# Local attention regrouped into three PSUM banks a head, with its projection, rotation, inverses and output product in a new order

**Profiler page.** The page is one execution under the profiler, slowest core; times in us unless marked ns, Lnnn a source line. Parts: engine busy times, 40 slices in busy tenths (PEclk is TensorE's granted clock), DMA queues, the critical chain, the costliest instruction groups (busy, mean ns, idle before and its releaser), DMA issues.

```text
span 1870.6 us, 25222 instructions
## 1 busy us (share of the span) xinstructions
PE 1743.7 (93%) x7078; PEld 1203.6 (64%) x7078; DVE 1309.9 (70%) x1562; ACT 938.5 (50%) x1262; POOL 651.3 (35%) x546
## 2 busy tenths in 40 slices
PE   6999999999999799999999999988979899978998
PEld 3666666666646577777767775654557487467586
DVE  4687787878778799999999996376476311666212
ACT  4222222222218699999999995363355233345232
POOL 3111111111104466666666664000225133426042
PEclk8999999999998899999999999999979899969899
DMA  5576766767564745544555551001110221110021
GB/s 179 150 176 176 178 175 173 179 174 178 142 171 130 253 150 156 164 156 155 158 164 154 157 159 57 3 1 57 74 46 1 85 78 41 55 44 1 17 90 51
DMA packets 160376, 220.26 MB, mean 118 GB/s; under 512 B 14192, under 2 KB 84208, under 8 KB 159152
## 3 DMA queue, kind: packets, MB, share of 16 engines
q1 hardware_dynamic: 160304, 219.38, 40.3%
HBM read 144.74 MB, written 72.35 MB: 116 GB/s over the span
## 4 chain that ended last, share of the span: by engine, by line
PE 69%; issue 15%; DVE 9%; ACT 3%; POOL 3%; DMA 2%; DVEq 0%; SPq 0%; POOLq 0%; ACTq 0%
PE out L557 20%; PE out L625 7%; PE scores L613 6%; PE out L626 6%; PE scores L614 6%; PE scores L578 5%; PE scores L700 2%; PE out L940 2%; PE scores L924 1%; PE scores L940 1%; ACT q_hi_twice L961 1%; DVE p_lo_ring L1353 1%; DVE cross_max L1329 1%; POOL c_v_hi_lo L1776 1%; DMA k_one_ring<-k_kept 1%
## 5 line engine op out<-in xcount | busy, mean ns | idle before, releaser
L1329 DVE TENSOR_REDUCE cross_max<-scores 128x1024 f32 (+1 forms) x272 | 318.8, 1219 | 101.0 <-PE scores L578 101.0
L1353 DVE TENSOR_TENSOR p_lo_ring<-scores,p_hi_ring 128x1024 fp32r<-128x1024 f32 x272 | 330.8, 1216 | 18.6 <-ACT scores L1047 18.0
L1046 ACT ACTIVATE p_hi_ring<-scores 128x1024 fp32r<-128x1024 f32 x272 | 279.3, 1027 | 55.0 <-PE scores L614 50.9
L1047 ACT ACTIVATE scores<-scores 128x1024 f32<-128x1024 f32 x272 | 277.6, 1021 | 0.0
L613 PE MATMUL scores<-q_hi_twice,k_ring 128*128 128x512 f32 x544 | 229.0, 421 | 13.5 <-DMA k_one_ring<-k_kept 11.9
L625 PE MATMUL out<-p_hi_ring,v_ring 128*128 128x512 f32 x544 | 230.7, 424 | 6.4 <-DVE p_lo_ring L1353 6.4
L1672 POOL TENSOR_TENSOR den_last<-den_last,p_lo_ring 128x512 f32<-128x512 f32 x128 | 166.2, 1299 | 154.3 <-DVE p_lo_ring L1353 153.8
L614 PE MATMUL scores<-q_lo_shift,k_one_ring 65*128 65x512 f32 x544 | 217.6, 400 | 0.0
L1644 POOL TENSOR_TENSOR ctx_lo<-probs,ctx_hi 128x512 fp32r<-128x512 f32 x64 | 83.6, 1308 | 379.1 <-ACT ctx_hi L961 379.1
L626 PE MATMUL out<-p_lo_ring,v_ring 128*128 128x512 f32 x544 | 215.5, 396 | 0.0
L1669 POOL TENSOR_TENSOR den_last<-den_last,p_hi_ring 128x512 f32<-128x512 f32 x128 | 165.6, 1294 | 23.2 <-ACT p_hi_ring L1046 7.0
(11 more groups left out here) (282 smaller groups left out, 3088.4 us busy)
## 6 DMA issues: line engine op xcount, KB each, us to landing
v_kept<-out_acc SPq DMA_DIRECT2D x68, 512.0 KB, 3.4
k_ring<-k_kept SPq DMA_DIRECT2D x136, 256.0 KB, 3.0
v_ring<-v_kept SPq DMA_DIRECT2D x136, 256.0 KB, 2.7
k_kept<-probs_hi SPq DMA_DIRECT2D x136, 128.0 KB, 2.3
k_kept<-probs_lo SPq DMA_DIRECT2D x136, 128.0 KB, 2.2
k_one_ring<-k_kept SPq DMA_DIRECT2D x136, 128.0 KB, 3.2
ffn_ring<-wffn SPq DMA_DIRECT2D x22, 768.0 KB, 4.4
probs<-ctx_t SPq DMA_DIRECT2D x64, 256.0 KB, 4.2
```

The lines of the kernel that those rows point to most:

```text
L1046: nc.scalar.activation(PHR[:, k, :, :], SP[k][:], ACT.Exp, scale=SCALE_A).then_inc(e_hi, 1)
L1047: nc.scalar.activation(SP[k][:], SP[k][:], ACT.Exp, scale=SCALE_A).then_inc(e_done, 1)
L1329: nc.vector.tensor_reduce(CMX[:, 2 * p:2 * p + 2, qt, at].rearrange("p h c -> p (h c)"), SP[j % 3][:], AX_X, ALU.max).then_inc(ap_used, 1)
L1353: tt(PLR[:, k, :, :], SP[k][:], PHR[:, k, :, :], ALU.subtract).then_inc(pl_done, 1)
```

**Timings so far.**

| | before |
|---|---|
| measured median, us | 1869.65 |
| the profiled execution's own time, us | 1872.42 |
| span of the profile, us | 1870.6 |
| mean granted TensorE clock | 0.951 |
| TensorE busy | 1743.7 us (93%) |
| VectorE busy | 1309.9 us (70%) |
| ScalarE busy | 938.5 us (50%) |
| GpSimd busy | 651.3 us (35%) |

**Reference program.**

```python
def _layer(x, wqkv, qs, ksc, wo, lg, lb, w1, b1, w2, b2):
    h = shift_token(x)
    q, k, v = jnp.split(h @ wqkv, 3, axis=-1)      # 8 heads of 64
    q, k, v = (to_heads(q), to_heads(k), to_heads(v))
    q = l2norm(q) * qs
    k = l2norm(k) * ksc
    q, k = rotary_xpos(q, k)                       # q*cos*scale + rotate_half(q)*sin*scale
    o = local_attention(q, k, v)                   # 8.0 * q.k, mask, softmax, times v
    x = x + o.transpose(0, 2, 1, 3).reshape(b, n, INNER) @ wo
    ...                                            # shift, layer norm, gelu-gated feed-forward
mask = (i < j) | (i > j + WINDOW) | (j == -1)      # WINDOW = 256
for l in range(2):
    x = _layer(x, wqkv[l], ...)
```

**Change tried.** The scores of a head lie in three PSUM banks, so that two heads have six banks and the outputs the other two. All heads' maxima come first, from keys and queries of 64 rows, with three reductions a head (the last over two banks at once); the rows of negated maxima go through the output banks, two heads at a time. ScalarE's two exponentials take a head's 1152 columns each, the second in place. The value operand becomes values, ones and low values, so that the denominators come out of the value products; VectorE inverts them in halves of 256 columns, GpSimd multiplies. The rotation is made on unscaled projections, and the norm is multiplied afterwards; GpSimd makes the sine part, its addition and the low part of the values. The second copy of the queries is a DMA. The output product goes pair by pair, also in the two attentions before, and the reciprocals of the latent attention are halved too.

```diff
...
-        Vc = sb(st, "c_v_hi_lo", [P, 1, NT, H, 2 * DH], F32R)
+        Vc = sb(st, "c_v_hi_one_lo", [P, NT, H, 3 * DH], F32R)
...
+        ALL = st.enter_context(nc.psum_tensor("banks", [P, 8, N], F32))
+        SP = [ALL[:, 2 * t:2 * t + 2, :] for t in range(3)]
+        OB2 = ALL[:, 6:8, :]
...
+        def local_banks(h):
+            unit = (h + 1) % 2
+            return ALL[:, 3 * unit:3 * unit + 3, :]
+        def local_tile(banks, t):
+            cols = queries_of(t, True)
+            a = 2 * P if t == 3 else 0
+            return banks[:, min(t, 2), a:a + cols.stop - cols.start]
+        def local_keys(banks, qt):
+            keys = keys_of(qt, True)
+            a = P if qt == 1 else 0
+            return banks[:, max(qt - 1, 0), a:a + keys.stop - keys.start]
+        def probs_at(h, low):
+            a = (2 * (h % 2) + low) * LOCAL
+            return PHL[:, a:a + LOCAL].rearrange("p (b n) -> p b n", b=3)
...
+                for p in range(PAIRS):
+                    sp.wait_ge(tr_act, 2 * PAIRS * l + PAIRS + p + 1)
+                    for h in (2 * p, 2 * p + 1):
+                        r = DH * (h % 2)
+                        sp.dma_start(QD[DH - r:P - r, h, :].bitcast(F32),
+                                     QD[r:r + DH, h, :].bitcast(F32)).then_inc(q_twice[p], 16)
...
             def out_product(w, o, n, ready):
-                for d in range(KT):
-                    for x in range(n):
-                        if d == 0:
-                            ready(x)
+                for x in range(n):
+                    ready(x)
+                    for d in range(KT):
                         last = mm(S[d][:], w[:, x, d * P:(d + 1) * P], o[:, x, :], start=(x == 0), stop=(x == n - 1))
-                    last.then_inc(out_ready, 1)
+                        if x == n - 1:
+                            last.then_inc(out_ready, 1)
...
+                def values_product(t):
+                    bank = S[t % 3]
+                    if t < 3:
+                        pe.wait_ge(rot_cos, l * QK + QT + t + 1)
+                    else:
+                        pe.wait_ge(v_whole, l * QT + 1)
+                    for k in range(KT):
+                        last = mm(bank, shifted[k][:, t * P:(t + 1) * P], wqkv_s[:, k, 2 * D:3 * D], start=(k == 0), stop=(k == KT - 1))
+                    last.then_inc(qkv_ready, 1)
...
+                def local_maxima(h):
+                    banks, rows = local_banks(h), slice(h % 2 * DH, h % 2 * DH + DH)
+                    local_wait(h)
+                    if h == 0:
+                        pe.wait_ge(tr_act, l * (2 * PAIRS) + 2 * PAIRS)
+                        pe.wait_ge(tr_dve, l * (2 * PAIRS) + PAIRS + 2)
+                    if h == 1:
+                        pe.wait_ge(v_whole, l * QT + QT)
+                    for qt in range(QT):
+                        mm(local_keys(banks, qt), QD[rows, h, qt * P:(qt + 1) * P], T1c[rows, h, keys_of(qt, True)],
+                           start=(qt != 1), stop=False)
+                    for qt in range(QT):
+                        dst = local_keys(banks, qt)
+                        if qt >= FAR:
+                            mm(dst[:, 0:P], idR[:], upper[:], start=False, stop=False)
+                        last = mm(dst[:, min(qt, FAR) * P:(min(qt, FAR) + 1) * P], idR[:], lower[:], start=False, stop=(qt > 0))
+                    last.then_inc(c_max, 1)
...
+                def local_scores(h):
+                    banks = local_banks(h)
+                    local_wait(H + h)
+                    if h % 2 == 0:
+                        pe.wait_ge(c_row, l * PAIRS + h // 2 + 1)
+                        pe.wait_ge(t2c_in[h // 2], l * 32 + 32)
+                        pe.wait_ge(q_twice[h // 2], l * 32 + 32)
+                    for t in range(NT):
+                        dst, keys, cols = local_tile(banks, t), slice(t * P, (t + 1) * P), queries_of(t, True)
+                        mm(dst, T1c[:, h, keys], QD[:, h, cols], start=(t != 3), stop=False)
+                        mm(dst[:, 0:P], idR[:], upper[:], start=False, stop=False)
+                        if t + FAR < QT:
+                            mm(dst[:, FAR * P:(FAR + 1) * P], idR[:], lower[:], start=False, stop=False)
+                        last = mm(dst, T2c[0:DH + 1, h, keys], Q2[0:DH + 1, h, cols], start=False, stop=(t != 2))
+                    last.then_inc(c_scores, 1)
+                def local_values(h):
+                    bank = OB2[:, h % 2, :]
+                    pe.wait_ge(c_free, l * (2 * H) + H + h + 1)
+                    if h >= 2:
+                        pe.wait_ge(c_den, l * H + h - 1)
+                        pe.wait_ge(c_o, l * H + h - 1)
+                    if h == 0:
+                        pe.wait_ge(c_row, l * PAIRS + PAIRS)
+                        pe.wait_ge(v_ones, l + 1)
+                        pe.wait_ge(v_low, l * QT + QT)
+                    for t in (1, 0, 2, 3):
+                        cols = queries_of(t, True)
+                        hi, lo, v = local_tile(probs_at(h, 0), t), local_tile(probs_at(h, 1), t), Vc[:, t, h, :]
+                        for part in (slice(0, P), slice(P, 3 * P)) if t == 0 else (slice(0, cols.stop - cols.start),):
+                            mm(bank[:, cols][:, part], v[:, 0:2 * DH], hi[:, part], start=(t == 1), stop=False)
+                        mm(bank[0:DH, cols], v[:, 2 * DH:3 * DH], hi, start=False, stop=False)
+                        last = mm(bank[:, cols], v[:, 0:2 * DH], lo, start=False, stop=(t == NT - 1))
+                    last.then_inc(c_pv, 1)
+                for i in range(QK):
...
+                transposed_keys()
+                values_product(0)
+                values_product(1)
+                transposed_queries()
+                values_product(2)
+                values_product(3)
+                local_maxima(0)
+                for p in range(3):
+                    local_maxima(2 * p + 1)
+                    local_maxima(2 * p + 2)
+                    local_rows(p)
+                local_maxima(7)
+                local_scores(0)
+                local_rows(3)
+                local_scores(1)
+                for h in range(H):
+                    local_values(h)
+                    if h + 2 < H:
+                        local_scores(h + 2)
                 pe.wait_ge(woc_in, l * 16 + 16)
-                out_product(woc_s, O, PAIRS, lambda p: pe.wait_ge(o_norm, l * H + H + 2 * p + 2))
+                out_product(woc_s, O, PAIRS, lambda p: pe.wait_ge(o_norm, 2 * (l * PAIRS + p) + 2))
...
                 def values_part(t):
                     act.wait_ge(qkv_ready, l * (3 * QT) + QK + t + 1)
-                    values_hi(S[t % NT], Vc, 0, t).then_inc(qkv_act, 1)
+                    if t == 0:
+                        act.wait_ge(rot_added, l * QK + QK)
+                    copy(Vc[:, t, :, 0:DH], S[t % 3].rearrange("p (h d) -> p h d", h=H)).then_inc(qkv_act, 1)
+                    copy(PF[:, t, :], S[t % 3]).then_inc(v_whole, 1)
                 def transposed_hi(n):
                     act.wait_ge(tr_ready, l * (2 * PAIRS) + n + 1)
                     bk, p = TB[n % NT], n % PAIRS
-                    (keys_hi(bk, T1c, 2 * p, 2 * p + 1) if n < PAIRS else queries_hi(bk, p)).then_inc(tr_act, 1)
-                for i in range(QK):
+                    keys_hi(bk, T1c if n < PAIRS else QD, 2 * p, 2 * p + 1).then_inc(tr_act, 1)
+                def slot_out(i):
                     act.wait_ge(qkv_ready, l * (3 * QT) + i + 1)
                     if i >= 2:
+                        act.wait_ge(rot_sin, l * QK + i - 1)
+                    copy(PF[:, i % 2, :], S[i % NT]).then_inc(qkv_act, 1)
+                    if i >= 2:
                         act.wait_ge(ss_ready, l * QK + i - 1)
-                    nc.scalar.activation([RC, AL][i % 2][:], S[i % NT][:], ACT.Square).then_inc(sq_ready, 1)
-                    copy(O[:, slot(i), :], S[i % NT][:]).then_inc(qkv_act, 1)
-                    if i == QT:
-                        root(0)
+                    act.wait_ge(qkv_act, l * (3 * QT) + i + 1)
+                    nc.scalar.activation(SQ[:, i % 2, :], PF[:, i % 2, :], ACT.Square).then_inc(sq_ready, 1)
+                for i in range(QT):
+                    slot_out(i)
+                root(0)
+                for i in range(QT, QK):
+                    slot_out(i)
+                transposed_hi(0)
                 root(1)
-                for t in (0, 1):
-                    values_part(t)
-                for n in range(PAIRS):
+                for n in range(1, PAIRS):
                     transposed_hi(n)
-                for t in (2, 3):
-                    values_part(t)
+                values_part(0)
+                values_part(1)
                 for n in range(PAIRS, 2 * PAIRS):
                     transposed_hi(n)
-                attention(STEP_C + l * H, SCALE_C, True, l * H + H)
+                values_part(2)
```

(202 more changed lines are left out.)

292 lines of the change are left out of this document (39 added, 253 removed).

**After the run.** Run time went down by 4.3%.

The changed kernel takes 1794.04 us (median of four runs, 1782.47 to 1796.03) against 1870.64: a ratio of 0.9566, 95% interval 0.953 to 0.9602. The profiled execution is its fastest one (1782.47 us, span 1779.9, mean granted clock 0.970), so its stages give back more than the medians' difference of 77 us. The granted clock is the share of full speed that TensorE was given in a stretch: 1.00 is 2.4 GHz, 0.50 is 1.2 GHz.

What follows compares the result with a forecast made beforehand. In the local-attention layers no engine was the limit by itself; work waited in turn. 30 us a layer, 60 in two, plus latent gains, less some 3 for GpSimd: 1869.7 less 64 to 66; likeliest 1804 us, range 1788 to 1824.

Steps and rivals of the forecast that it cites:

- 30 us a layer: Each of the two local-attention layers: projection 9 us less, attention 13 less, tail 8 less; 60 us in two.
- 63 us now, 50 after: Local attention, eight heads a layer: with the new order, heads limited by VectorE, 13 us less.
- 3.75 us a head: Local attention on VectorE: split 1.37, half a reciprocal 1.69, output copy 0.69; with gaps 3.9 us.
- About 14 us of maxima, a fill of 6: Start of the local attention: maxima of 1152 columns a head, near 1.5 us each, then a fill before the eight heads.
- 62 to 53, 9 us less: Layer projection: norm off the path, half the query copies gone, TensorE the limit with twelve products and transposes.
- The transposes were overpriced at 12 us: Layer projection: about 12 us of transposes on TensorE, counted with twelve products of 3.43 us as 53 us.
- GpSimd may fall behind, 3 us off the gain: Projection: GpSimd gets the rotation's addition and may fall behind TensorE; some 3 us taken off the gain.
- 9 us less, of which I keep 8: Layer tail: 10.3 us of output product runs by pairs while the last pair's inverse, about 5 us, is made.
- 4.5 in the latent attention: Latent attention's end: the last reciprocal and its scaling, 5 us, now lie beside the output product; 4.5 us.
- The forecast's bounds of the tail: First layer: from 1449.8 to 1472.2 denominators, inverses and 13.7 us of output product follow each other.
- Halved reciprocals smooth the latent loop by perhaps 2: Latent attention loop: reciprocals cut into halves smooth it, a gain of perhaps 2 us.
- The feed-forward part stays: Feed-forward part, along with the cross attention and the projections of context: no change in time.

Runs made afterwards that it cites:

- a second set: The changed kernel run once more with no edit, beside the follow-up runs: 1791.59 us, 0.9574 of the kernel before.

**Why the prediction was right, and which terms were off.**

The forecast was 1804 us, 1788 to 1824, faster; the kernel measured 1794.04 against 1870.64, and 1791.59 in a second set. The fastest execution, 1782.47, lies below that range. The main cause is that TensorE, which is busy for nearly all of the two layers' stages, has less to do and waits less there: 76 of the 90.7 us between the two profiled spans. In the local attention (33 us saved in two layers) its busy time in the first layer fell from 57.8 to 47.3 us and its idle time from 6.5 to 1.8, above all because five small products a head are gone. In the projection (27 us) a wait of 6.9 us fell to 1.3 in the first layer, and sixteen products that only keep TensorE warm went. In the tail (16 us) the output product starts earlier. The latent attention gave 11 us. The sum of the forecast had 30 us a layer and 6.5 in the latent attention; measured were 36.5 to 39.7 and 10.6. Its terms erred on the low side, and no large errors cancelled.

- **Attention: "63 us now, 50 after".** It went from 64.3 and 67.3 us to 49.1 in both layers, the largest part. The step that was incomplete was naming VectorE alone as the limit. Its 3.75 us a head was right as a sum (3.72 measured), but TensorE has about as much to do: in the last five heads it is busy for 18.2 of 20.0 us, and in the first heads, at a granted clock of 0.68, for 13.0 of 13.0. With only the five products that summed denominators and spread inverses put back ahead of each head's value products, a head took 5.34 us instead of 3.72, and the kernel 1832.3 us instead of 1791.6 to 1794. So taking them off TensorE is worth 8 x 1.62 = 13 us a layer. The exchange is worth less: the low values now need a value product of their own, some 0.54 us a head by the starts of its four matmuls (0.18, 0.18, 0.12 and 0.06 us to the next matmul), so an estimate of the net gain is 9 of the 15 to 18 us. The idle time of TensorE gave 4.7 us more in the first layer.
- **"About 14 us of maxima, a fill of 6".** The maxima took 16 us and the fill 4. The forecast also took the first layer's 63 us for both, but the second stood at 67.3 us, with a clock of 0.82.
- **Projection: "62 to 53, 9 us less".** Measured 63.3 to 49.8 us, 13.5 less. The mechanism was right: TensorE's wait of 6.9 us for the keys' low values is 1.3 now. The forecast did not name the sixteen products that only kept TensorE warm, 6.0 us before the first maximum; they are gone, and value products fill their place. With the old projection alone put back, these products and the wait included, the stages took 63.0 and 64.6 us and the kernel 1814.4, 22.8 more. The transposes were overpriced at 12 us: the keys' sixteen now take 1.9 us in one run, and the queries' four groups 4.5.
- **"GpSimd may fall behind, 3 us off the gain".** It cost nothing that the trace shows. Its rotation of a slot (128 rows of keys or queries) takes 2.7 us, and 3.6 while VectorE scales, and TensorE makes one in 3.43; it finished the last query slot 4 us after TensorE had, under the transposes of the keys and the first value products.
- **Tail: "9 us less, of which I keep 8", and 4.5 in the latent attention.** Measured 7.8 and 8.0, and 5.4. In the layers the size was right partly by luck. The forecast had all of it from product running under the last pair's inverse of about 5 us, and no more than that inverse can be hidden. With the product in columns again, block by block of output columns, the layers' tails grew by only 3.7 and 2.9 us. For the rest of the 8 us the traces show a product that starts 1.9 us after the last split instead of 8.3, since TensorE no longer has an inverse to spread first, and a granted clock of 1.00 where the first layer's tail had 0.86 (0.55 from 1453.0 to 1459.2, where TensorE waited). No run parts these two. In the latent attention the same step back cost 4.9 of the 5.4 us, so there the mechanism held. The kernel took 1803.2 us with it, 11.6 more. The forecast's bounds of the tail, 1449.8 and 1472.2, stand in none of its rows; from the end of the last split to that of the last addition it was 24.4 us.
- **"Halved reciprocals smooth the latent loop by perhaps 2".** This was undersized: 46.9 to 41.7 us, and 47.0 again with the reciprocals of a pair in one instruction of 512 columns, where the kernel took 11.9 us more. In the local attention the five last steps then took 3.1 and 4.5 us more, though the whole stages kept their length at a higher granted clock.
- **"The feed-forward part stays".** It fell by 1.1 and 1.5 us. Two parts of this the sum had not: its start is 2.7 us shorter (28.0 us from the tail's end to the first addition of its second product, 30.7 before), its later steps are 8.40 us instead of 8.24 each. With the output product in columns again the start took 30.8 us, so this part comes with the order of the output product.
- **The sum.** 60 and 4.5 and 2 less 3 is 63.5 us, which gives 1806; the likeliest value, 1804, takes less than 1 us of the 3 off.
- **The clock.** It does not explain the gain of the attention: at a granted clock near 0.86 the first layer's takes 64.3 us before and 49.1 after. In the projection and the tail it is a part of the gain, as 0.89 and 0.86 became 1.00, and there it goes with the waits: before, the clock was 0.50 to 0.78 in the 12 us after the projection's last product, which begin with the wait. It also explains the spread: the changed kernel's first attention took 49.1 us at 0.86 in one execution and 54.7 at 0.75 in another, with the same instructions. The Trainium skill, "TensorE: Matmul & The Clock Gate", Part 1, "What's actually happening", says that the monitor behind the gate runs freely and that the number of slow matmuls at a kernel's start therefore varies from run to run. The variation seen here is of that kind; no run shows its reason.

The single steps back (11.6, 11.9, 22.8 and 41 us) add up to more than the 80 us of their set. One reason is that the five products were put back with the extra value product of the low values still there, an estimated 4 us a layer; the clock of the attention also differed between the runs, which nobody set. How much of the attention's gain belongs to 64-row maxima or to grouped reductions was not tried.

**What to carry to other kernels.**

Before moving work off a busy matrix engine, list its small fp32 products: five of them a head cost 1.6 us here, and ones beside the values in the operand replace them at the price of about 0.5. Cut long VectorE instructions that stand between two splits of a pipelined loop into halves, even where the sum stays the same; it was worth 5 us of 47 in the latent loop. Put the product that needs the last result in the outer loop by operand, so that three quarters of it run while that result is made: here that order was worth 3 to 5 us in each of the three tails.

**What the hardware showed that was not expected.**

- The attention of one and the same instruction order took 44.7, 49.1, 51.9, 54.7 and 56.2 us at granted clocks of 1.00, 0.86, 0.80, 0.75 and 0.73. In the one of 49.1 us TensorE stood at 2.4 GHz for the first 11 us of maxima, then went to 1.2 GHz and stayed there for some 14 us, through the last maxima and the first heads. Its records show no gap worth the name ahead of the fall (11.95 of 12.0 us busy up to 1371), only matmuls of 64 rows, masks of 128 columns and the rows of maxima. In the others it fell 2 to 7 us into the stage. It did not fall among the same maxima in two traces: the first layer with the product by columns (the 44.7 us), and the second layer with whole reciprocals. Why stays open.
- The feed-forward step is 8.24 us in the kernel before and 8.40 in the changed kernel and every variant of it, at a granted clock of 1.00 in both and with the same products, 229 and 233 ns from one matmul of 128x512 to the next. What differs is where the operands and banks lie; the cause was not tried.
- A reciprocal of 128x512 takes 3.35 us where a copy of as many columns takes 0.69. The Trainium skill, "VectorE: DVE Perf Modes", "First, the fixed hardware budget", tells of an iterative divide with a repeat count of 8; the ratio here is 4.9, and no run shows how the one leads to the other.
